# ScalarE copies a group's pairs one group ahead, VectorE chooses ahead of the sums scan, and the far rows get a fourth buffer

### What is the reference?

```python
def _edge_conv(x, src, dst, w1, bb1, w2, bb2):       # 64 features, hidden width 256
    xi = x[dst]
    xj = x[src]
    m = jnp.concatenate([xi, xj - xi], axis=-1)
    h = jax.nn.relu(m @ w1 + bb1) @ w2 + bb2
    agg = jax.ops.segment_sum(h, dst, num_segments=N)
    cnt = jax.ops.segment_sum(jnp.ones((dst.shape[0],), h.dtype), dst, num_segments=N)
    return agg / jnp.maximum(cnt, 1.0)[:, None]

for l in range(3):
    x = _edge_conv(x, src, dst, W1[l], b1[l], W2[l], b2[l])
    if l < 2:
        x = relu(x)
out = layernorm(x_in + x)
```

### What was edited?

ScalarE's near copy of group n+1 moves from behind the hidden copies of group n to right behind the feature copy of group n. VectorE's choice becomes a function; it is called for group 0 ahead of the layers, and for group n+1 between the rows of group n-2 and the sums scan of group n-1. The jobs before layer 0 use four buffers in place of three, and there are 64 of them; inside layer 0 the jobs use three of the four, in rounds as before.

```diff
--- before.py
+++ after.py
@@ -65,10 +65,11 @@
 PIECES = 7
 PIECE = PER // PIECES
 RUN = 7
-JOB_SLOTS = 3
+JOB_SLOTS = 4
+LATE_SLOTS = 3
 ROUND = 2 * SLOTS
 EARLY = 36
-BEFORE = 63
+BEFORE = 64
 HALF = PER // 2
 LOOK_FIRST = 12
 SEGS = 7
@@ -469,12 +470,12 @@
             sp.wait_ge(same_prev_made, 2)
             sp.wait_ge(job_cleared, JOB_SLOTS)
 
-            def finish_job(m, i, j):
+            def finish_job(m, i, j, slots=JOB_SLOTS):
                 if isinstance(m, int) and m >= NG:
                     return
                 wait_alone(sp, job_gathered[j], 16 * T * (i + 1))
-                if not isinstance(m, int) or m + JOB_SLOTS < NG:
-                    sp.dma_start(job_idx[j][:, :], src_i[:, cols(m + JOB_SLOTS)]).then_inc(job_idx_loaded[j], 16)
+                if not isinstance(m, int) or m + slots < NG:
+                    sp.dma_start(job_idx[j][:, :], src_i[:, cols(m + slots)]).then_inc(job_idx_loaded[j], 16)
                 sp.dma_start(by_group(xj_rows)[bass.ds(m, 1), :, :].rearrange("a p n -> p (a n)"),
                              job_rows[j][:, :, :].rearrange("p t w -> p (t w)")).then_inc(job_stored[j], 16)
 
@@ -487,7 +488,7 @@
                 for j in range(JOB_SLOTS):
                     finish_job(i * JOB_SLOTS + j, i, j)
             for j in range(JOB_SLOTS):
-                sp.wait_ge(job_stored[j], 16 * -(-(SLOTS - j) // JOB_SLOTS))
+                sp.wait_ge(job_stored[j], 16)
             for k in range(SLOTS):
                 load_far(k, k)
             with sp.Fori(EARLY // JOB_SLOTS, BEFORE // JOB_SLOTS) as i:
@@ -498,10 +499,11 @@
                 n = i * ROUND + k
                 jobs = BEFORE // JOB_SLOTS + i
                 if k == 0 and (not isinstance(n, int) or n < NG // ROUND * ROUND):
-                    for j in range(JOB_SLOTS):
+                    for j in range(LATE_SLOTS):
                         wait_alone(sp, job_stored[j], 16 * jobs)
                 if isinstance(n, int) and n >= NG // ROUND * ROUND:
-                    sp.wait_ge(job_stored[k], 16 * jobs)
+                    late = n - BEFORE
+                    sp.wait_ge(job_stored[late % LATE_SLOTS], 16 * (BEFORE // JOB_SLOTS + late // LATE_SLOTS + 1))
                 if not isinstance(n, int) or n >= SLOTS:
                     wait_alone(sp, turned, n - SLOTS + 1)
                     wait_alone(sp, places_kept, n - SLOTS + 1)
@@ -509,7 +511,7 @@
                 if not isinstance(n, int) or n < NG // ROUND * ROUND:
                     for j, at in enumerate((2, 5, 7)):
                         if k == at:
-                            finish_job(jobs * JOB_SLOTS + j, jobs, j)
+                            finish_job(BEFORE + i * LATE_SLOTS + j, jobs, j, LATE_SLOTS)
 
             over_groups(sp, load_round, size=ROUND, peel=2)
 
@@ -632,7 +634,7 @@
                 if not isinstance(n, int) or n < NG // ROUND * ROUND:
                     for j, at in enumerate((0, 3, 6)):
                         if k == at:
-                            gather_job(jobs * JOB_SLOTS + j, jobs, j)
+                            gather_job(BEFORE + i * LATE_SLOTS + j, jobs, j)
                 wait_alone(pool, pair_idx_loaded[s], 16 * (use + 1))
                 for a in range(T // 2):
                     pool.indirect_dma_start(
@@ -965,6 +967,10 @@
                         by_copy = xj_part(l) if l else slice(0, P)
                         act.activation(feat[k % 2][by_copy, 0:span(l, n)], feat_ps[k % 2][by_copy, 0:span(l, n)], ACT.Copy)\
                             .then_inc(feat_copied, 1)
+                    if l == 0 and exists(n + 1):
+                        s_next, use = (k + 1) % SLOTS, i + (k + 1) // SLOTS
+                        act.wait_ge(paired[s_next], 16 * (T // 2) * (use + 1))
+                        act.activation(near_half(0, s_next), paired_rows[s_next][:, :, :], ACT.Copy).then_inc(copied, 1)
                     g = n - 1
                     if exists(g):
                         b = (k - 1) % 2
@@ -991,10 +997,6 @@
                             act.wait_ge(hidden_made, 2 * (at + n) + h + 1)
                             act.activation(hidden[b][:, h, 0:span(l, n)], hidden_ps[:, h, 0:span(l, n)], ACT.Relu,
                                            bias=b1_sb[:, l * HH + h:l * HH + h + 1]).then_inc(hidden_kept, 1)
-                    if l == 0 and exists(n + 1):
-                        s_next, use = (k + 1) % SLOTS, i + (k + 1) // SLOTS
-                        act.wait_ge(paired[s_next], 16 * (T // 2) * (use + 1))
-                        act.activation(near_half(0, s_next), paired_rows[s_next][:, :, :], ACT.Copy).then_inc(copied, 1)
                     if l == 0 and exists(n) and k % 2 == 0:
                         a = k // 2
                         if isinstance(n, int) and n >= NG // SLOTS * SLOTS:
@@ -1264,6 +1266,19 @@
             for v in value:
                 dve.memset(v[COUNT:COUNT + 1, :], 1.0)
 
+            def choose(n, k):
+
+                wait_alone(dve, copied, n + 1)
+                if not isinstance(n, int) or n >= 2:
+                    wait_alone(dve, feat_copied, n - 1)
+                dve.tensor_copy(same_ps[k % 2], same_prev[:, bass.ds(n * T + 1, T // 2, 2)]).then_inc(same_shown, 1)
+                wait_alone(dve, same_shown, n + 1)
+                dve.copy_predicated(near_half(0, k)[:, 1:T:2, :],
+                                    same_ps[k % 2].unsqueeze(2).broadcast_to([P, T // 2, D]),
+                                    paired_rows[k][:, 0:T:2, :]).then_inc(chosen, 1)
+
+            choose(0, 0)
+
             for l in range(L):
                 at = l * NG
                 if l == 1:
@@ -1271,15 +1286,6 @@
 
                 def stages(i, k):
                     n = i * SLOTS + k
-                    if l == 0 and exists(n):
-
-                        wait_alone(dve, copied, n + 1)
-                        wait_alone(dve, feat_copied, n - 1)
-                        dve.tensor_copy(same_ps[k % 2], same_prev[:, bass.ds(n * T + 1, T // 2, 2)]).then_inc(same_shown, 1)
-                        wait_alone(dve, same_shown, n + 1)
-                        dve.copy_predicated(near_half(0, k)[:, 1:T:2, :],
-                                            same_ps[k % 2].unsqueeze(2).broadcast_to([P, T // 2, D]),
-                                            paired_rows[k][:, 0:T:2, :]).then_inc(chosen, 1)
                     if exists(n) and l == 0:
 
                         dve.wait_ge(far_loaded[k], 16 * (i + 1))
@@ -1318,6 +1324,8 @@
                         dve.scalar_tensor_tensor(rows_out[0:w, :, wide - D:wide], back_ps[0:w, :, 0:D], 0.0,
                                                  inv[b][0:w, 1, :].unsqueeze(2).broadcast_to([w, T, D]), ALU.max, ALU.mult)\
                             .then_inc(rows_made, 1)
+                    if l == 0 and exists(n + 1):
+                        choose(n + 1, (k + 1) % SLOTS)
                     m = n - 1
                     b = (k - 1) % 2
                     start = isinstance(m, int) and m == 0
```

### Where does the old version spend its time?

One profiled execution on the slowest core, in us unless ns is written; L12 is line 12 of the kernel. 1 busy time (PEld: TensorE's weight loads), 2 busy tenths in 40 slices (PEclk: granted clock), 3 DMA queues, 4 the chain that ended last, 5 costly groups with the idle time before them and its releaser, 6 DMA issues.

```text
span 2317.7 us, 41428 instructions
## 1 busy us (share of the span) xinstructions
PE 1516.1 (65%) x7205; PEld 798.0 (34%) x7205; DVE 1419.1 (61%) x3859; ACT 1280.2 (55%) x2852; POOL 1499.8 (65%) x1592
## 2 busy tenths in 40 slices
PE   6844534767666667676888888868888888830000
PEld 2223422333333333333444444434444444420000
DVE  6986971333343333345777777756666666668877
ACT  6940002444444444444555555546666666668888
POOL 7666777444444544416777777757777777757776
PEclk9977766899999999998999999989999999975555
DMA  8767993333333433324444444435555555545555
GB/s 150 170 168 228 261 249 71 79 85 82 82 84 84 82 83 82 84 55 71 79 80 79 81 79 79 80 65 93 106 106 104 107 106 104 104 107 156 157 152 141
DMA packets 524950, 255.96 MB, mean 110 GB/s; under 512 B 371164, under 2 KB 492769, under 8 KB 524919
## 3 DMA queue, kind: packets, MB, share of 16 engines
q0 software_dynamic: 50400, 64.88, 18.0%
q10 hardware_dynamic: 213078, 111.72, 18.0%
q1 hardware_dynamic: 261440, 79.04, 15.0%
HBM read 150.88 MB, written 103.66 MB: 110 GB/s over the span
## 4 chain that ended last, share of the span: by engine, by line
POOL 27%; PE 23%; issue 20%; DMA 19%; DVE 5%; ACT 2%; ACTq 2%; DVEq 1%; SPq 1%; POOLq 0%
POOL rows L607 21%; PE hidden_ps L852 9%; DMA rows<-edge_rows,idx 8%; PE value_ps L819 6%; PE feat_ps L791 4%; DMA xj_rows<-job_rows 3%; DMA idx<-start_of 3%; DMA job_rows<-x_in,job_idx 3%; POOL job_rows L625 2%; PE back_ps L833 2%; POOL rows L666 2%; POOL job_rows L617 2%; DMA job_rows<-node_table,job_idx 2%; ACT rows L997 1%; PE mask_ps L805 1%
## 5 line engine op out<-in xcount | busy, mean ns | idle before, releaser
L607 POOL DMA_INDIRECT rows<-edge_rows,idx x784 | 741.2, 945 | 285.5 <-issue 227.3
L852 PE MATMUL hidden_ps<-arena,w_sb 128*128 128x512 f32 x1176 | 592.2, 627 | 14.6 <-DVE arena L1298 7.7
L975 ACT ACTIVATE arena<-value_ps,b_sb 64x256 f32<-64x256 f32 x588 | 276.3, 470 | 332.4 <-PE value_ps L819 319.5
L791 PE MATMUL feat_ps<-ident,rows 128*128 128x128 f32 x1176 | 206.6, 302 | 377.3 <-DVE rows L1280 236.9
L992 ACT ACTIVATE arena<-hidden_ps,b_sb 128x512 f32<-128x512 f32 x588 | 395.0, 686 | 59.7 <-PE hidden_ps L852 48.5
L638 POOL DMA_INDIRECT paired_rows<-next_rows,pair_idx x196 | 184.9, 944 | 294.9 <-DMA pair_idx<-dst_word 251.8
L966 ACT ACTIVATE arena<-feat_ps 64x512 f32<-64x512 f32 (+1 forms) x294 | 174.2, 592 | 352.8 <-PE feat_ps L791 327.1
L791 PEld LDWEIGHTS feat_ps<-ident,rows 128*128 128x128 f32 x1176 | 135.2, 149 | 613.5 <-issue 263.5
L819 PE MATMUL value_ps<-arena,w_sb 128*64 128x256 f32 (+1 forms) x2352 | 344.8, 417 | 1.1 <-ACT arena L992 1.1
L1332 DVE TENSOR_TENSOR_SCAN arena<-mask_ps,arena 65x512 f32<-65x512 f32 x196 | 250.0, 1275 | 130.7 <-ACT arena L975 127.6
L852 PEld LDWEIGHTS hidden_ps<-arena,w_sb 128*128 128x128 f32 x1176 | 202.7, 192 | 282.3 <-issue 277.3
(11 more groups left out here) (163 smaller groups left out, 1641.8 us busy)
## 6 DMA issues: line engine op xcount, KB each, us to landing
edge_rows<-made_all ACTq DMA_DIRECT2D x294, 128.0 KB
rows<-edge_rows SPq DMA_DIRECT2D x196, 128.0 KB
rows<-edge_rows,idx POOLq DMA_INDIRECT x980
xj_rows<-job_rows SPq DMA_DIRECT2D x98, 130.0 KB
node_table<-arena ACTq DMA_DIRECT2D x7, 1820.0 KB
rows<-xj_rows SPq DMA_DIRECT2D x98, 130.0 KB, 2.7
edge_rows<-made_all ACTq DMA_DIRECT2D x98, 130.0 KB
arena<-x_in ACTq DMA_DIRECT2D x7, 1792.0 KB, 12.5
```

The lines of the kernel that those rows point to most:

```text
L607: pool.indirect_dma_start(out=places[:, t, :], out_offset=None, in_=table, in_offset=bass.IndirectOffsetOnAxis(ap=idx[k][:, t:t + 1], axis ...
L791: last = pe.transpose(feat_ps[k % 2][:, t:G:T], rows[k][:, t, 1:1 + 2 * D], ident[:, :])
L852: pe.matmul(hidden_ps[:, h, 0:span(l, n)], w1_sb[:, l, h * P:(h + 1) * P], feat[b][:, 0:span(l, n)], start=True, stop=True).then_inc(hidde ...
L975: last = act.activation(value[b][0:D, e * G // 2:e * G // 2 + c], value_ps[e * D:(e + 1) * D, 0:c], ACT.Identity, bias=b2_sb[e * D:(e + 1) ...
```

### What were the times without the change?

| | |
|---|---|
| time, median of 3 | 2311.13 us |
| profiled execution, its own time | 2319.47 us |
| span in the profile | 2317.7 us |
| PE matmul busy | 1516.1 us (65%) |
| VectorE (DVE) busy | 1419.1 us (61%) |
| ScalarE (ACT) busy | 1280.2 us (55%) |
| GpSimd (POOL) busy | 1499.8 us (65%) |

### Did it help?

New time over old: 0.8938, so faster.

The changed kernel takes 2066.45 us (median of four runs, 2065.14 to 2068.82), against 2311.77 us for the kernel before it in the same comparison: 0.8938 of its time, 95% interval 0.8923 to 0.8954. That is 245 us less.

A forecast was written before the change was run, and what follows sets the result against it. Layer 0's serial step was taken as the bound, with GpSimd the next limit after the change. From 2311 us, less 190 us for the shorter step, plus 5 us for one more job, gives about 2126 us, range 2090 to 2200 us.

The forecast's parts named there:

- the step after the change: Layer 0, one group: 6.67 less the 2.1 us gap gives 4.6 us, taken as 4.65 us.
- The step before: Layer 0, one group's serial loop: 6.67 us, from x59 pair gathers in 200 us read as about 30 groups.
- the clock's gain: TensorE in layer 0: granted clock 0.93, but 1.00 in busier layer 1, would shorten the step a little.
- GpSimd's bursts: Layer 0: a job adds four gathers at once; with ScalarE's fuller step this should take back the clock's small gain.
- GpSimd's limit: Next limit in layer 0: 200 us less 76.1 us waiting leaves 124 us for 30 groups, 4.1 us each.
- The forecast's gain of 2.0 us a group: Layer 0: about 95 groups times 2.0 us saves 190 us.
- the one job more: Before layer 0: four more gathers cost near 5 us at 1.2 us spacing; the fourth buffer gives back little.
- The strongest way to the other side: Layer 0: late pairs hold ScalarE's near copy and both products; step 6.9 us, about 2335 us; slower given 0.04.

### Why the prediction fell short of the gain

The main cause of the 245 us is that two operations left the path between TensorE's first product and its next transposes: the near copy, in which ScalarE copies the gathered pairs into the rows, and the choice, in which VectorE overwrites the odd rows. In layer 0 that path held 2.1 us a group in which TensorE had nothing to do; over 200 us it waited 61.9 us before and 2.5 us after. With the new order alone and the old three buffers the kernel took 2072.75 us against 2310.47 us, 238 us less, and with the fourth buffer alone 2301.97 us, 8.5 us less.

This mechanism was forecast: near copy and choice run under TensorE's products, and the gap of 2.1 us goes. The measured 2066 us lie 60 us under the forecast 2126 us, and terms of the sum were mis-sized, the step after the change above all (point 2).

1. The step before was read as 6.67 us, by rounding 59 pair gathers in 200 us, which are 29.5 groups, up to "about 30 groups"; the 116 transposes of the same 200 us are 29 groups. Counted over the whole layer by its 97 near copies (378.5 to 1036.1 us) the step was 6.85 us. That is 0.18 us a group, 17 us in all.

2. The step after was put at 4.65 us: 6.67 less 2.1 and hardly more, with the clock's gain called "a little" and cancelled by GpSimd's bursts. Here the reasoning failed: it took the gap at its own length, though the clock was the gap's second price. The kernel before with four useless products in the gap had a granted clock of 1.00 in place of 0.92, steps of 6.34 us in place of 6.85 us, and took 50 us less (ratio 0.979). Those 0.5 us a group are slow-clock steps of some 7.7 us among steps of 6.3 us: in a slow one the transposes took 1.12 us in place of 0.66 us, with the same gap. Taken off the 6.85 us together with the gap they leave 4.24 us, and the changed kernel's steady step is 4.26 us, all of it TensorE's own work. The Trainium skill, page "TensorE: Matmul & The Clock Gate", section "A second HAM failure mode: psum-queue depth-cycling", tells of a kernel where "the PE micro-idles between MM groups frequently enough that HAM oscillates", HAM being its name for the clock gate; by that rule short gaps of each step can cost clock. These traces agree, with 0.92 at a gap of 2.1 us a step, while a gap of 1.1 us a step left it at 1.00.

3. GpSimd's limit was mis-sized too, with little harm. The forecast had it at 4.1 us a group, well under the step of 4.65 us. In the trace it issued a gather each 1.25 us without a pause from 407 to 748 us, which is 4.32 us a group and more than TensorE's 4.26 us, so that it, and no longer TensorE, set the mean there, 4.35 us. The mean step of the whole layer, 4.39 us, lies only 0.13 us above TensorE's steady one, and that also holds the first groups at the low clock. How the 0.13 us divide was not isolated, as no run had fewer gathers. The forecast's gain of 2.0 us a group was 2.46 us, 236.5 us in place of 190 us.

4. Ahead of layer 0 the forecast was 5 us more, for the one job more. It was 8.5 us less (6 to 12 us by the interval), since GpSimd's waits for the far rows' stores, 34.2 us up to 385 us, fell to 1.2 us with four buffers; some 11 us of that went into a new wait, for the node table to be stored. The forecast took the stretch as filled with issue and gave these waits no term, though its trace held them, 28.2 us ahead of 223 us and 6.0 us behind it.

The account closes: 46 us for the step (236.5 less 190) and 13.5 us ahead of layer 0 make the 60 us.

The strongest way to the other side, late pairs that hold ScalarE in mid-step, did occur, but seldom: the near copy waited nine times in the layer, 9.4 us in all. A larger threat is half of the change: with only the choice ahead and the near copy in its old place the kernel took 2422 us, 112 us more than before, as the scan of the sums then waits behind a choice that is itself late, and the granted clock fell to 0.81. With only the near copy ahead it took 2156 us, 154 us less. The two moves are worth 238 us only together.

### What carries over to other kernels?

An idle gap that comes back in each step has two prices, its own length and what the granted clock loses by it; read the spread of the steps (here 6.3 and 7.7 us for the same work), and take the short steps, not the mean, as the base from which the gap is subtracted. Whether the clock follows the gap can be tried with useless products in it, before any reordering. Count groups over a whole stage by a row that occurs once a group, and add up each resource's waits over the whole stretch before calling it full. When two limits lie close, as 4.26 us of TensorE and 4.32 us of GpSimd here, compare them by counted instructions times their spacing; the time that GpSimd had left beside its waits, 4.1 us a group, was too low a figure for its limit.

### What did the runs show of the hardware?

- The granted clock of TensorE followed the gap. With only the choice ahead TensorE idled 2.5 us of a step, which took 6.9 to 7.0 us at the full clock, and the clock was 0.81; in the kernel before it idled 2.1 us of 6.3 us, at 0.92. With only the near copy ahead it idled 1.1 us of 5.3 us, and with four useless products in the old gap 0.4 us of 6.3 us, both at 1.00. At 0.81 the mean step was 8.1 us, against 6.85 us at 0.92.
- GpSimd's gathers, issued back to back, started 1.25 us apart, the far rows' like the pairs' (0.94 us each and 0.3 us of issue).
- One f32 product of 128x128 weights with 128x256 data took 0.46 to 0.47 us at the full clock (four took 1.89 us, six 2.75 us), where the four of the second product, with 128x64 weights and as many columns, took 1.08 us together, 0.27 us each.
